# One core, one launch: a wavelet tokenizer, attention and 16 experts; the tokenizer's steps are spread over other ticks, its row parts are copied by VectorE's multiplication, and the layer norms' normalise runs on ScalarE

## The chip, the cores and the metric

The kernel runs on one core of a Trainium2 chip. The metric is the device time of one launch in microseconds (us), the median of several runs. A core has five engines that run their own instruction lists in order and wait for each other by semaphores: TensorE (PE; its weight loads are PEld), VectorE (DVE), ScalarE (ACT), GpSimd (POOL) and SyncE (SP, which here only issues DMAs).

## What is computed

Sixteen images of 256x256 pass through one transformer layer. B is 16, a row of an image is a token (S = 256 tokens of D = 256 channels).

```python
# tokenizer, per image: three levels of Haar analysis, gates, synthesis
for _ in range(3):
    cur, h, v, d = dwt2(cur); details.append((h, v, d))
rec = cur * sigmoid(cur.reshape(B, -1) @ Wa + ba)[:, :, None]
for (h, v, d), (Wd, bd) in zip(reversed(details), det_params):
    w = softmax(stack([h, v, d]).reshape(B, -1) @ Wd + bd)
    rec = idwt2(rec, h * w[:, 0], v * w[:, 1], d * w[:, 2])
# layer
h = rec
h = h + attention(layernorm(h))      # 16 heads of 16 channels, causal
h = h + experts(layernorm(h))        # router with hidden 128, 16 experts of 512, top 32 of each image
layernorm(x) = (x - mean) / sqrt(var + 1e-5)
```

## The kernel before, in words

The program has two blocks, one after the other. The first (`front`) does the tokenizer, both layer norms, the attention and the routing of the first eight images for all 16 images. The second (`experts`) goes through 32 units of an expert and half of the images, and is almost only matmuls.

`front` is a software pipeline written by hand. Every engine has a function `ticks` that walks through the same numbered ticks; a table of offsets (L174 to L178) says at which tick after its image's start a step runs, `due(t, off)` gives the image `b` whose step it is, and an image starts every 12 ticks. So in the steady part each tick does one of 12 pieces for several images at once. Here **place** p means the tick's number modulo 12; in places 0 to 11 PE makes the 12 score pieces of one image (`scores`), then the 12 pieces for the exponentials of an earlier image (`exp_scores`), ACT exponentiates each (`exps`, L778) and rounds it to half precision (`probs_hi`, L785), POOL subtracts (`probs_lo`, L337), PE multiplies with V (`times_v`, L606), and DVE takes the maximum of each score piece (`max_scores`, L930 and L934) and sums the outputs (`outputs`, L948). There is no other order than these tables and the order of the `if` lines within one tick.

The tokenizer's steps of one image, with their offset names and their places before:

- HA, places 9 to 11, POOL: three column Haar steps (`halves`, L351/L352) into the tile `col_parts`; its input comes by an SP DMA (`rows_in`).
- TP, place 0, PE: `row_parts` (L614), a 128x512 matmul of the column parts into a PSUM tile. In the same place ACT copies that tile to `scaled_parts` (`parts_left`, L804).
- PR, place 1, DVE: `products` (L1065) multiplies the row parts with two planes of gate weights; it waits for ACT's copy.
- SU and PL, places 2 and 3, DVE: `part_sums` (L1070, L1072) and `level_parts` (L1077).
- ZP, place 4, PE: `level_sums` (L619), a matmul with ones. ZA, place 5, DVE: `gate_args` (L1081 to L1085). EZ, place 6, ACT: `gate_exp` (L797). GA and SG, places 7 and 8, DVE: `gate_weights`, `seg_scales` (L1089 to L1099). SC, place 9, ACT: `scale_parts` (L809), four pieces.
- SP_, place 10, PE: `row_synthesis` (L624). SY, place 11, DVE: `col_synthesis` (L1106 to L1120), which gives the image's rows in `hacc`.

The score pieces, `row_parts`, `level_sums` and `row_synthesis` share two PSUM tiles (`SR`) in turn: each of them waits until DVE has read what was written two turns before (`free_ring`). On DVE, `gate_args`, `col_synthesis` and `products` stand at the head of a tick, ahead of `outputs` and `max_scores`; on ACT, `gate_exp` and `scale_parts` stand at the head of a tick, ahead of `exps`.

The layer norm of an image (LN1 ahead of the attention, starting at place 0; LN2 ahead of the experts, starting at place 6) takes seven ticks: statistics on DVE (L963, L968), a power on POOL (`rstd`, L330/L332), four small steps on DVE (L972 to L985), and `normalise` (L990), two instructions of 128x256 on DVE, at place 7 for LN1 and place 0 for LN2. Its result goes to PE's transposes (L715, L755), LN2's also by an SP DMA to DRAM (L510).

Projections: q at PE places 6 and 7, k at 8 and 9, v at 0 and 1 (L532); their bias copies on ACT are `q_hi` at place 8 and `k_hi` at place 10 (L793), the rests on DVE `q_lo` at place 9 and `k_lo` at place 11 (L940).

Of the kernel before, what the change touches and what calls it, by code (L numbers as in the profile page):

```python
# [165 lines left out]
def front(nc, x, Wa, ba, Wd, bd, Wq, Wk, Wv, bq, bk, bv, rw1, WT, hacc, rh, q_dram, k_dram, hn_dram, out, ident, identb, maskS,  # L166
# [10 lines left out]
    TK = LN1 - 15  # L177
    HA, TP, PR, SU, PL, ZP, ZA, EZ, GA, SG, SC, SP_, SY = 0, 3, 4, 5, 6, 7, 8, 9, 10, 11, 12, 13, 14  # L178
# [3 lines left out]
    with ExitStack() as ctx:  # L182
# [14 lines left out]
        yp = [[sb(f"rstd_pow{n}_{i}", [P, 2]) for i in range(2)] for n in range(2)]  # L197
        Xr = sb("x_rows", [P, 2, D])
# [4 lines left out]
        ones = sb("ones", [P, P])  # L203
# [13 lines left out]
        with ExitStack() as first:  # L217
# [30 lines left out]
        yy = [[DP[:, 292 + 4 * n + 2 * i:294 + 4 * n + 2 * i] for i in range(2)] for n in range(2)]  # L248
# [69 lines left out]
        def _(g):  # L318
# [89 lines left out]
            G.memset(ones[:], 1.0).then_inc(const0, 1)  # L408
# [20 lines left out]
        def _(sp):  # L429
# [42 lines left out]
            def ticks(t0, t1):  # L472
                for t in range(t0, t1):
# [46 lines left out]
        def _(pe):  # L520
# [95 lines left out]
            def level_sums(b):  # L616
                bank = free_ring("sums", b)
                pe.wait_ge(part_done, b + 1)
                pe.matmul(bank[:, 0:8], ones[:], pl[:].rearrange("p l o -> p (l o)"), start=True, stop=True).then_inc(z_ps, 1)  # L619

            def row_synthesis(b):
                bank = free_ring("synthesis", b)
                pe.wait_ge(scaled, 4 * (b + 1))
                pe.matmul(bank[:], QaT[:], Ts[:], start=True, stop=True).then_inc(syn_ps, 1)  # L624

            def ticks(t0, t1):
                for t in range(t0, t1):
# [81 lines left out]
                    if r == 0:  # L709
                        pe.wait_ge(ln1_done, b + 1)  # L710
# [36 lines left out]
                    if r == 0:  # L747
                        pe.wait_ge(ln2_done, b + 1)
# [18 lines left out]
        def _(act):  # L767
# [154 lines left out]
        def _(v):  # L922
# [42 lines left out]
            def ln_aggr(n, b):  # L965
                v.wait_ge(ln[n], 8 * b + 2)
# [602 lines left out]
```

## Time and profile before

| | us |
|---|---|
| median of 3 runs (1115.25 to 1119.46) | 1118.27 |
| the profiled execution's own time | 1120.55 |
| its span, first to last instruction | 1118.8 |
| the block `front`, until PE's first matmul of the experts | 537.18 |
| PE busy over the span | 986.2 (88%) |

The page of the profile gives busy times, a timeline in 40 slices, the DMA queues, the chain that ended last and the costliest groups. The other views that are used below: the busy times and the granted clock of TensorE in stretches of time, the list of who waited for whom, the timeline (instructions in order of time), and the groups of instructions by line. In the timeline and the groups "out<-in" names tiles, with buffer numbers left out; a bracket at a row's end tells how long the engine sat idle ahead of it and which instruction released it.

### The profile page before, as it was taken

Reading aid. Unit: us, or ns where it says so; the run is one execution under the profiler, and the core shown is the slowest. Engines: PE = TensorE matmul, PEld = TensorE weight load, DVE = VectorE, ACT = ScalarE, POOL = GpSimd, SP = SyncE. Lnnn points to the kernel's source line nnn. Section 1 sums busy time; section 2 is a strip of 40 time slices with the busy share of each in tenths; the row PEclk is TensorE's granted clock in tenths of the full one; section 3 lists DMA queues with packets and bytes.
Section 4 is the critical chain, followed back from the end, with each engine's and each line's share of the span. In section 5 each row is a group of like instructions: output and inputs, shape, how many; then the busy total and the mean of one; then the engine's idle time right before and its main releaser. Section 6 shows DMA issues by size and latency. Waiting matters only on the chain.

```text
span 1118.8 us, 19512 instructions
## 1 busy us (share of the span) xinstructions
PE 986.2 (88%) x6966; PEld 827.9 (74%) x6966; DVE 668.2 (60%) x1650; ACT 605.7 (54%) x1164; POOL 724.1 (65%) x708
## 2 busy tenths in 40 slices
PE   3567888888887889886799999999999999999996
PEld 1346766666666667664688888888888888888885
DVE  4678888878888777667745444453544535444441
ACT  2222666757677688787444444444444544445442
POOL 5642577767777768898376657575565756657544
PEclk9987999989999889898999999999999999999998
DMA  3097766676667667621254654455554554555333
GB/s 94 22 175 120 111 115 125 125 124 125 124 125 125 115 115 140 100 88 44 98 117 77 142 118 81 113 104 110 107 91 114 108 108 95 101 117 104 72 52 38
DMA packets 103833, 116.92 MB, mean 105 GB/s; under 512 B 11380, under 2 KB 91448, under 8 KB 103736
## 3 DMA queue, kind: packets, MB, share of 16 engines
q1 hardware_dynamic: 77344, 81.04, 34.7%
q0 software_dynamic: 24576, 33.57, 18.5%
q8 instruction: 56, 0.92, 0.4%
q10 hardware_dynamic: 1816, 1.06, 0.3%
q14 instruction: 41, 0.34, 0.1%
HBM read 73.16 MB, written 41.94 MB: 103 GB/s over the span
## 4 chain that ended last, share of the span: by engine, by line
PE 48%; POOL 1%; DVE 1%; issue 1%; ACT 0%; DMA 0%; POOLq 0%; DVEq 0%
PE y_ps L1420 15%; PE gate_ps L1398 15%; PE value_ps L1398 15%; PE xT_ps L1381 2%; POOL out L1353 1%; POOL x_rows L1343 0%; DVE hidden_lo L1502 0%; DMA x_rows<-normed_scratch,slot_row 0%; DVE xg_lo L1498 0%; DVE top_index_f L1533 0%; DVE top_index L126 0%; DVE hidden L1512 0%; ACT L1463 0%; DVE top L122 0%; DVE work L128 0%
## 5 line engine op out<-in xcount | busy, mean ns | idle before, releaser
L1353 POOL DMA_INDIRECT out<-y_rows,slot_row x128 | 204.8, 1600 | 176.3 <-ACT y_rows L1456 146.1
L337 POOL TENSOR_TENSOR probs_k<-probs_full,probs_k 128x512 f16<-128x512 f32 x192 | 221.6, 1161 | 88.3 <-ACT probs_k L785 86.4
L1512 DVE TENSOR_TENSOR hidden<-silu_g,value_ps 128x512 f32<-128x512 f32 x128 | 88.1, 688 | 294.1 <-PE value_ps L1398 160.9
L1463 ACT ACTIVATE silu_g<-gate_ps 128x512 f32<-128x512 f32 x128 | 76.6, 598 | 271.2 <-PE gate_ps L1398 271.2
L778 ACT ACTIVATE probs_full<-scoresT_ps,log 128x512 f32<-128x512 f32 x192 | 131.7, 686 | 105.1 <-PE scoresT_ps L577 67.2
L1343 POOL DMA_INDIRECT x_rows<-normed_scratch,slot_row x124 | 135.8, 1095 | 42.5 <-issue 37.2
L1420 PE MATMUL y_ps<-w_hi,hidden_hi 128*128 128x256 f32 x512 | 144.8, 283 | 1.2 <-DVE hidden_lo L1502 1.1
L1420 PE MATMUL y_ps<-w_hi,hidden_lo 128*128 128x256 f32 x512 | 144.5, 282 | 0.0
L1420 PE MATMUL y_ps<-w_lo,hidden_hi 128*128 128x256 f32 x512 | 144.4, 282 | 0.0
L785 ACT ACTIVATE probs_k<-probs_full 128x512 f16<-128x512 f32 x192 | 120.0, 625 | 0.0
L1398 PE MATMUL gate_ps<-xg_hi,w_hi 128*128 128x512 f32 x256 | 103.2, 403 | 1.2 <-DVE xg_lo L1498 1.2
L1398 PE MATMUL gate_ps<-xg_lo,w_hi 128*128 128x512 f32 x256 | 100.5, 393 | 0.0
L1398 PE MATMUL value_ps<-xg_hi,w_lo 128*128 128x512 f32 x256 | 100.4, 392 | 0.0
L1398 PE MATMUL gate_ps<-xg_hi,w_lo 128*128 128x512 f32 x256 | 100.4, 392 | 0.0
L1398 PE MATMUL value_ps<-xg_hi,w_hi 128*128 128x512 f32 x256 | 100.3, 392 | 0.0
L1398 PE MATMUL value_ps<-xg_lo,w_hi 128*128 128x512 f32 x256 | 100.3, 392 | 0.0
L1420 PEld LDWEIGHTS y_ps<-w_hi,hidden_hi 128*128 128x128 f32 x512 | 97.2, 190 | 2.9 <-DVE hidden_lo L1502 1.6
L1420 PEld LDWEIGHTS y_ps<-w_lo,hidden_hi 128*128 128x128 f32 x512 | 97.3, 190 | 1.3
L934 DVE TENSOR_REDUCE row_max<-scores_ps 128x2 f32<-128x512 f32 x128 | 85.6, 670 | 21.1 <-PE scores_ps L561 21.1
L1420 PEld LDWEIGHTS y_ps<-w_hi,hidden_lo 128*128 128x128 f32 x512 | 97.3, 190 | 0.0
L1448 ACT ACTIVATE hidden_hi<-hidden 128x512 fp32r<-128x512 f32 x128 | 80.1, 626 | 18.0 <-DVE hidden L1512 18.0
L1502 DVE TENSOR_TENSOR hidden_lo<-hidden,hidden_hi 128x512 fp32r<-128x512 f32 x128 | 89.2, 697 | 0.1
(253 smaller groups left out, 2404.6 us busy)
## 6 DMA issues: line engine op xcount, KB each, us to landing
w_raw<-in_L_ffn_w SPq DMA_DIRECT2D x48, 512.0 KB, 4.1
q_stack<-q_scratch SPq DMA_DIRECT2D x96, 128.0 KB, 5.1
k_stack<-k_scratch SPq DMA_DIRECT2D x96, 128.0 KB, 8.0
x_rows<-in_x SPq DMA_DIRECT2D x16, 256.0 KB, 3.0
q_scratch<-q_hi SPq DMA_DIRECT2D x16, 256.0 KB, 2.2
q_scratch<-q_lo SPq DMA_DIRECT2D x16, 256.0 KB, 2.6
k_scratch<-k_hi SPq DMA_DIRECT2D x16, 256.0 KB, 2.2
k_scratch<-k_lo SPq DMA_DIRECT2D x16, 256.0 KB, 3.1
```

Source lines behind the costliest of these rows:

```text
L337: G.tensor_tensor(probs(b, 1, n), pf[N % 4][:].rearrange("p (a q) -> p a q", a=4 if n % 3 == 2 else 2), probs(b, 0, n), ALU.subtract).then ...
L778: A.activation(pf[N % 4][:], TR[n % 2][:], ACT.Exp, bias=shift[:], scale=float(HD) ** -0.5).then_inc(exp_done, 1)
L785: A.activation(probs(b, 0, n), pf[N % 4][:].rearrange("p (a q) -> p a q", a=4 if n % 3 == 2 else 2), ACT.Copy).then_inc(pa_done, 1)
L934: V.tensor_reduce(m[:, 1, 2 * j:2 * j + 2], ring("scores", b, n)[:].rearrange("p (a k) -> p a k", a=2), AX.X, ALU.max).then_inc(s_left, 1)
L1343: G.indirect_dma_start(out=xr[U % 2][:, j, :], out_offset=None, in_=hn_dram, in_offset=bass.IndirectOffsetOnAxis(ap=sel.idx[:, c, j, e:e + ...
L1353: G.indirect_dma_start(out=rows, out_offset=bass.IndirectOffsetOnAxis(ap=sel.idx[:, c, j, e:e + 1], axis=0), in_=ys[U % 2][:, j, :], in_of ...
L1398: ins = pe.matmul(bank[ft % 2][:], w[m][wi][:, kt * F + ft * P:kt * F + (ft + 1) * P], xg[U % 2][xi][:, kt, :], start=(n == 0), stop=(n == 5))
L1420: ins = pe.matmul(YP[st // 2][:, st % 2, :], hp[hi_][:, ft, st * P:(st + 1) * P], w[2][wi][:, ft * D:(ft + 1) * D], start=(ft == 0 and st ...
L1448: A.activation(hp[0][:, ft, :], hf[ft % 2][:], ACT.Copy).then_inc(hh_done, 1)
L1463: A.activation(sg[ft % 2][:], GP[ft % 2][:], ACT.Silu).then_inc(silu_done, 1)
L1502: V.tensor_tensor(hp[1][:, ft, :], hf[ft % 2][:], hp[0][:, ft, :].bitcast(F32), ALU.subtract).then_inc(hl_done, 1)
L1512: V.tensor_tensor(hf[ft % 2][:], sg[ft % 2][:], VP[ft % 2][:], ALU.mult).then_inc(hf_done, 1)
```

## The change

Five things are edited; the functions on PE, POOL and SP compute what they did.

```diff
-    TK = LN1 - 15
-    HA, TP, PR, SU, PL, ZP, ZA, EZ, GA, SG, SC, SP_, SY = 0, 3, 4, 5, 6, 7, 8, 9, 10, 11, 12, 13, 14
+    TK = LN1 - 16
+    HA, TP, PR, SU, PL, ZP, ZA, EZ, GA, SG, SC, SP_, SY = 0, 5, 6, 6, 7, 9, 9, 10, 11, 12, 13, 15, 15
...
-        YP = sb("col_parts", [P, 2, 2 * D])
-        Ts = sb("scaled_parts", [P, 2 * D])
-        Vw = sb("gate_weights", [P, 2, 2 * D])
+        YP = sb("col_parts", [P, 3, 2 * D])
+        Ts = YP[:, 2, :]
+        VT = sb("gate_weights", [P, 3, 2 * D])
+        Vw, ones = VT[:, 0:2, :], VT[:, 2, 0:P]
...
+            def normalise(n, b, dst, done):
+                act.wait_ge(ln[n], 9 * (b + 1))
+                for tt in range(2):
+                    A.activation(dst[:, tt, :], hacc[:, tiles(b), :][:, tt, :], ACT.Identity, bias=nm[n][b % 2][:, tt:tt + 1],
+                                 scale=yy[n][b % 2][:, tt:tt + 1]).then_inc(done, 1)
...
-            def parts_left(b):
-                act.wait_ge(t_ps, b + 1)
-                if b:
-                    act.wait_ge(syn_done, b)
-                    act.wait_ge(s_left, RG["synthesis", b - 1, 0] + 1)
-                A.activation(Ts[:], ring("parts", b)[:], ACT.Copy).then_inc(t_left, 1)
...
-            def normalise(n, b, dst, done):
-                v.wait_ge(ln[n], 8 * b + 8)
-                for tt in range(2):
-                    ins = V.scalar_tensor_tensor(dst[:, tt, :], hacc[:, tiles(b), :][:, tt, :], mv[n][b % 2][:, tt, 0:1],
-                                                 yy[n][b % 2][:, tt:tt + 1].broadcast_to([P, D]), ALU.subtract, ALU.mult)
-                ins.then_inc(done, 1)
+            def ln_shift(n, b):
+                v.wait_ge(ln[n], 9 * b + 8)
+                V.scalar_tensor_tensor(nm[n][b % 2][:], mv[n][b % 2][:, :, 0], -1.0, yy[n][b % 2][:], ALU.mult, ALU.mult).then_inc(ln[n], 1)
...
             def products(b):
-                v.wait_ge(t_left, b + 1)
+                v.wait_ge(t_ps, b + 1)
...
-                V.tensor_tensor(YP[:], ring("parts", b)[:].rearrange("p (o n) -> p o n", o=1).broadcast_to([P, 2, 2 * D]), Vw[:],
+                V.tensor_tensor(YP[:], ring("parts", b)[:].rearrange("p (o n) -> p o n", o=1).broadcast_to([P, 3, 2 * D]), VT[:],
                                 ALU.mult).then_inc(s_left, 1)
```

- The offsets. By places: the column Haar steps move from 9 to 11 to 8 to 10, `row_parts` from 0 to 1, `products` from 1 to 2, `level_sums` on PE from 4 to 5, `row_synthesis` from 10 to 11. The other steps keep their places.
- The order within a tick. DVE's `gate_args` and `col_synthesis` move from the head of a tick to its end, behind the score maximum, the rests and the layer norms; ACT's `gate_exp` and `scale_parts` likewise, behind `exps`, `probs_hi`, the copies of q, k and v and the others.
- The row parts. ACT's copy is gone; `products` multiplies by a third plane that is all ones and so writes the copy itself, 128x1536 in place of 128x1024 elements, and waits for PE alone.
- The layer norms. `normalise` runs on ACT as scale times input plus bias, at place 8 for LN1 (a tick later than before) and at place 1 for LN2 (likewise), behind `probs_hi` and ahead of the projections' copies. DVE adds one small instruction for the bias, `ln_shift`; `rstd` is kept in SBUF in place of PSUM.
- The waits that count the layer norms' steps follow.

How the change moves instructions, at the three places that matter. On ACT, from the second half of place 8 to place 10, where the tokenizer's scaling and the copies of q and k stand (`hn` is the layer norm's result; a tile of the scores' exponentials has buffer numbers behind its name). Before:

```order
L785 ACTIVATE probs_k_0_0<-probs_full 128x512
L793 ACTIVATE q_hi<-mix_a_ps,bqk 128x256 x2
L892 ACTIVATE v_ones<-v_rest 128x32x16
L809 ACTIVATE scaled_parts<-scaled_parts,seg_scale 128x64 x2
L809 ACTIVATE scaled_parts<-scaled_parts,seg_scale 128x128
L809 ACTIVATE scaled_parts<-scaled_parts,seg_scale 128x256
L778 ACTIVATE probs_full<-scoresT_ps,log 128x512
L785 ACTIVATE probs_k_0_0<-probs_full 128x512
L778 ACTIVATE probs_full<-scoresT_ps,log 128x512
L785 ACTIVATE probs_k_0_0<-probs_full 128x512
L793 ACTIVATE k_hi<-mix_b_ps,bqk 128x256 x2
```

The same stretch in the change (line numbers are those of the changed file):

```order
L786 ACTIVATE probs_k_0_0<-probs_full 128x512
L799 ACTIVATE hn<-hacc,neg_mean_rstd_0,rstd_0 128x256 x2
L794 ACTIVATE q_hi<-mix_a_ps,bqk 128x256 x2
L897 ACTIVATE v_ones<-v_rest 128x32x16
L779 ACTIVATE probs_full<-scoresT_ps,log 128x512
L786 ACTIVATE probs_k_0_0<-probs_full 128x512
L809 ACTIVATE col_parts<-col_parts,seg_scale 128x64 x2
L809 ACTIVATE col_parts<-col_parts,seg_scale 128x128
L809 ACTIVATE col_parts<-col_parts,seg_scale 128x256
L779 ACTIVATE probs_full<-scoresT_ps,log 128x512
L786 ACTIVATE probs_k_0_0<-probs_full 128x512
L794 ACTIVATE k_hi<-mix_b_ps,bqk 128x256 x2
```

The two normalise instructions stand ahead of `q_hi`, and the scaling stands behind one more exponential and its rounding.

On DVE, from the end of `col_synthesis` (its last instruction writes `hacc`) to `products`. Before:

```order
L1120 TENSOR_TENSOR hacc<-scaled_parts,scores_ps 128x256
L948 TENSOR_REDUCE vector_ps<-out_ps 128x128
L950 RECIPROCAL rden<-out_ps 128x8
L934 TENSOR_REDUCE row_max<-scores_ps 128x2
L940 SCALAR_TENSOR_TENSOR k_lo<-mix_b_ps,bqk,k_hi 128x256 x2
L981 TENSOR_TENSOR vector_ps<-vector_ps,rstd_pow_0 128x2
L930 TENSOR_REDUCE row_max<-scores_ps 128x4
L963 BN_STATS stats_1<-hacc 128x6 x2
L985 SCALAR_TENSOR_TENSOR vector_ps<-vector_ps,rstd_pow_0 128x2
L990 SCALAR_TENSOR_TENSOR hn<-hacc,mean_var_0,vector_ps 128x256 x2
L957 TENSOR_TENSOR attn_norm<-vector_ps,rden 128x2x64
```

In the change:

```order
L1126 TENSOR_TENSOR hacc<-col_parts,scores_ps 128x256
L938 TENSOR_REDUCE row_max<-scores_ps 128x4
L971 BN_STATS stats_0<-hacc 128x6 x2
L993 SCALAR_TENSOR_TENSOR rstd_1<-vector_ps,rstd_pow_1 128x2
L997 SCALAR_TENSOR_TENSOR neg_mean_rstd_1<-mean_var_1,rstd_1 128x2
L965 TENSOR_TENSOR attn_norm<-vector_ps,rden 128x2x64
L938 TENSOR_REDUCE row_max<-scores_ps 128x4
L976 BN_AGGR mean_var_0<-stats_0 128x2 x2
L1071 TENSOR_TENSOR col_parts<-scores_ps,gate_weights 128x1536
```

`outputs`, the maximum of place 11 and `k_lo` now stand ahead of `col_synthesis`, the normalise is gone, and the product comes one score maximum later.

On PE, the stretch of places 4 and 5 with the matmul of the level sums. Before, where it stands at the end of place 4's score piece:

```order
L715 MATMUL mix_a_ps<-ident,hn 128x128 x4
L559 MATMUL scores_ps<-k_stack,q_stack 128x256 x2
L561 MATMUL scores_ps<-maskS,identb 128x2x128
L619 MATMUL scores_ps<-level_sums,ones 128x8
L575 MATMUL scoresT_ps<-q_stack,k_stack 128x512
L577 MATMUL scoresT_ps<-maskT,identb 128x2x128
```

In the change it stands behind place 5's:

```order
L560 MATMUL scores_ps<-k_stack,q_stack 128x256 x2
L562 MATMUL scores_ps<-maskS,identb 128x2x128
L620 MATMUL scores_ps<-level_sums,gate_weights 128x8
L576 MATMUL scoresT_ps<-q_stack,k_stack 128x512
L578 MATMUL scoresT_ps<-maskT,identb 128x2x128
L756 MATMUL mix_b_ps<-ident,hn 128x128 x4
```

It is one score piece later on PE, while DVE's `level_parts`, whose result it reads, keeps its place 3.

## Rows read from the trace of the kernel before

**Rows 1.** Page, part 1: busy us, share of the span, instructions of each engine.

```profile
PE 986.2 (88%) x6966; PEld 827.9 (74%) x6966; DVE 668.2 (60%) x1650; ACT 605.7 (54%) x1164; POOL 724.1 (65%) x708
```

**Rows 2.** Stretches from one `row_parts` to the next; length, busy, clock, DMA; ten in all.

```profile
core 0: us, PE busy (x) PEld busy (x) DVE busy (x) ACT busy (x) POOL busy (x), PEclk, DMA share, GB/s
...
287.71:316.02 28.31, 23.61 (x224) 18.64 (x225) 22.98 (x71) 19.71 (x40) 21.27 (x26) 0.94 0.69 124
...
342.97:369.91 26.94, 22.19 (x224) 17.95 (x225) 23.00 (x72) 19.71 (x40) 21.28 (x26) 0.99 0.70 120
...
sum 277.35, PE 232.76 PEld 185.97 DVE 226.15 ACT 194.66 POOL 206.71; mean PE 23.28 PEld 18.60 DVE 22.62 ACT 19.47 POOL 20.67
```

**Rows 3.** Who waited for whom, 342.97 to 369.91: us, times, longest.

```profile
PE scores_ps L614 <- POOL col_parts L352: 2.1, 1, 2.1
DVE col_parts L1065 <- ACT scaled_parts L804: 2.1, 1, 2.1
...
PE scores_ps L619 <- DVE level_sums L1077: 1.7, 1, 1.7
...
PE scores_ps L624 <- ACT scaled_parts L809: 0.9, 1, 0.9
```

**Rows 4.** Stretches ahead of and from a `row_parts`: length, busy times, clock, DMA.

```profile
286.00:287.50 1.50, 0.00 (x0) 0.00 (x0) 1.50 (x5) 0.46 (x2) 1.50 (x3) 1.00 0.14 48
287.70:290.50 2.80, 2.79 (x6) 1.40 (x7) 1.13 (x4) 0.00 (x0) 0.98 (x1) 0.50 1.07 250
```

**Rows 5.** Timeline, 339 to 356: start us, us, engine, line; DVE and one PE row.

```profile
339.31 0.42 DVE L1120 TENSOR_TENSOR hacc<-scaled_parts,scores_ps 128x256 f32<-128x256 f32 x1
...
340.78 0.87 DVE L940 SCALAR_TENSOR_TENSOR k_lo<-mix_b_ps,bqk,k_hi 128x256 fp32r<-128x256 f32 x2
...
343.17 0.87 DVE L990 SCALAR_TENSOR_TENSOR hn<-hacc,mean_var,vector_ps 128x256 f32<-128x256 f32 x2
343.96 0.28 DVE L957 TENSOR_TENSOR attn_norm<-vector_ps,rden 128x128 f32<-128x128 f32 x1
...
353.28 0.15 DVE L1081 TENSOR_TENSOR vector_ps<-scores_ps,bias_dif 128x8 f32<-128x8 f32 x1
...
354.08 0.57 DVE L948 TENSOR_REDUCE vector_ps<-out_ps 128x128 f32<-128x384 f32 x1 [0.25 <-PE out_ps L606]
...
354.67 0.64 DVE L934 TENSOR_REDUCE row_max<-scores_ps 128x2 f32<-128x512 f32 x1
...
355.05 0.48 PE L559 MATMUL scores_ps<-k_stack,q_stack 96*128 96x256 f32 x2
```

**Rows 6.** Timeline, 359 to 369, ACT and DVE.

```profile
359.83 0.69 ACT L778 ACTIVATE probs_full<-scoresT_ps,log 128x512 f32<-128x512 f32 x1 [0.58 <-PE scoresT_ps L577]
...
364.74 0.22 DVE L1106 COPY scaled_parts<-scores_ps 128x64 f32<-128x64 f32 x1 [0.53 <-PE scores_ps L624]
...
365.10 0.69 ACT L778 ACTIVATE probs_full<-scoresT_ps,log 128x512 f32<-128x512 f32 x1 [0.55 <-PE scoresT_ps L577]
...
366.21 0.83 ACT L793 ACTIVATE k_hi<-mix_b_ps,bqk 128x256 fp32r<-128x256 f32 x2
366.24 0.41 DVE L1120 TENSOR_TENSOR hacc<-scaled_parts,scores_ps 128x256 f32<-128x256 f32 x1
```

**Rows 7.** Groups by line and shape, whole span: count, busy us, mean ns, idle before.

```profile
L1065 DVE TENSOR_TENSOR col_parts<-scores_ps,gate_weights 128x1024 f32<-128x1024 f32 x16 | 19.5, 1220 | 25.1 <-ACT scaled_parts L804 24.6 <-issue 0.5
L1193 DVE TENSOR_TENSOR v_rest<-mix_a_ps,bv_bcast 128x512 f32<-128x512 f32 x16 | 10.9, 679 | 0.0
L985 DVE SCALAR_TENSOR_TENSOR vector_ps<-vector_ps,rstd_pow 128x2 f32<-128x2 f32 x32 | 5.0, 158 | 0.2
L809 ACT ACTIVATE scaled_parts<-scaled_parts,seg_scale 128x256 f32<-128x256 f32 x16 | 8.0, 499 | 0.0
```

**Rows 8.** Timeline of the third image in the pipeline's filling: ACT's copy of the row parts.

```profile
43.30 0.60 ACT L804 ACTIVATE scaled_parts<-scores_ps 128x512 f32<-128x512 f32 x1 [4.26 <-DVE hacc L1120]
```

**Rows 9.** Timeline near the end of `front`: one of PE's routing matmuls.

```profile
524.82 1.36 PEld L647 LDWEIGHTS scores_ps<-router_hidden,rw_shifted 128*128 128x128 f32 x4 [2.78 <-ACT router_hidden L832]
```

More of the change, by code:

```diff
@@ L197, in front @@
         yp = [[sb(f"rstd_pow{n}_{i}", [P, 2]) for i in range(2)] for n in range(2)]
+        yy = [[sb(f"rstd{n}_{i}", [P, 2]) for i in range(2)] for n in range(2)]
+        nm = [[sb(f"neg_mean_rstd{n}_{i}", [P, 2]) for i in range(2)] for n in range(2)]
         Xr = sb("x_rows", [P, 2, D])
-        YP = sb("col_parts", [P, 2, 2 * D])
-        Ts = sb("scaled_parts", [P, 2 * D])
-        Vw = sb("gate_weights", [P, 2, 2 * D])
+        YP = sb("col_parts", [P, 3, 2 * D])
+        Ts = YP[:, 2, :]
+        VT = sb("gate_weights", [P, 3, 2 * D])
+        Vw, ones = VT[:, 0:2, :], VT[:, 2, 0:P]
         Qa, QaT = sb("row_haar", [P, P]), sb("row_haar_T", [P, P])
-        ones = sb("ones", [P, P])
         lmask = sb("level_mask", [P, 4, 8])
@@ L247, in front @@
         ww = [DP[:, 288 + 2 * n:290 + 2 * n] for n in range(2)]
-        yy = [[DP[:, 292 + 4 * n + 2 * i:294 + 4 * n + 2 * i] for i in range(2)] for n in range(2)]
         part = DP[:, 300:316].rearrange("p (o s) -> p o s", o=2)
@@ L407, in _ @@
                             pattern=[[-1, P]], channel_multiplier=1).then_inc(const_done, 1)
-            G.memset(ones[:], 1.0).then_inc(const0, 1)
+            G.memset(VT[:, 2, :], 1.0).then_inc(const0, 1)
             G.memset(maskS[:], 0.0).then_inc(const0, 1)
@@ L618, in level_sums @@
                 pe.wait_ge(part_done, b + 1)
-                pe.matmul(bank[:, 0:8], ones[:], pl[:].rearrange("p l o -> p (l o)"), start=True, stop=True).then_inc(z_ps, 1)
+                pe.matmul(bank[:, 0:8], ones, pl[:].rearrange("p l o -> p (l o)"), start=True, stop=True).then_inc(z_ps, 1)
             def row_synthesis(b):
@@ L623, in row_synthesis @@
                 pe.wait_ge(scaled, 4 * (b + 1))
-                pe.matmul(bank[:], QaT[:], Ts[:], start=True, stop=True).then_inc(syn_ps, 1)
+                pe.matmul(bank[:], QaT[:], Ts, start=True, stop=True).then_inc(syn_ps, 1)
             def ticks(t0, t1):
@@ L865, in ticks @@
                         probs_hi(b, r)
+                    b, r = due(t, LN1 + 8)
+                    if r == 0:
+                        if b:
+                            act.wait_ge(xT_ps, b)
+                        normalise(0, b, hn1, ln1_done)
+                    b, r = due(t, LN2 + 7)
+                    if r == 0:
+                        if b:
+                            act.wait_ge(hT_ps, b)
+                            act.wait_ge(hn_out, 16 * b)
+                        normalise(1, b, hn2, ln2_done)
                     b, r = due(t, XT + 1)
@@ L902, in ticks @@
                         A.activation(rh[:, b * S:(b + 1) * S], MA[:, 0, :], ACT.Copy).then_inc(rh_done, 1)
-                    b, r = due(t, TK + TP)
+                    b, r = due(t, TK + EZ)
                     if r == 0:
-                        parts_left(b)
+                        gate_exp(b)
+                    b, r = due(t, TK + SC)
+                    if r == 0:
+                        scale_parts(b)
             for i, w in enumerate((Wq, Wk, Wv)):
@@ L965, in ln_aggr @@
             def ln_aggr(n, b):
-                v.wait_ge(ln[n], 8 * b + 2)
+                v.wait_ge(ln[n], 9 * b + 2)
                 for tt in range(2):
@@ L1160, in ticks @@
                         products(b)
-                    b, r = due(t, TK + ZA)
-                    if r == 0:
-                        gate_args(b)
-                    b, r = due(t, TK + SY)
-                    if r == 0:
-                        col_synthesis(b)
                     b, r = due(t, EX + 7)
@@ L1210, in ticks @@
                     if r == 7:
-                        if b:
-                            v.wait_ge(xT_ps, b)
-                        normalise(0, b, hn1, ln1_done)
+                        ln_shift(0, b)
                     b, r = due(t, LN2)
@@ L1227, in ticks @@
                         ln_rstd(1, b)
-                        if b:
-                            v.wait_ge(hT_ps, b)
-                            v.wait_ge(hn_out, 16 * b)
-                        normalise(1, b, hn2, ln2_done)
+                        ln_shift(1, b)
                     b, r = due(t, EX + 8)
@@ L1240, in ticks @@
                         level_parts(b)
+                    b, r = due(t, TK + ZA)
+                    if r == 0:
+                        gate_args(b)
+                    b, r = due(t, TK + SY)
+                    if r == 0:
+                        col_synthesis(b)
                     b, r = due(t, TK + GA)
```

33 lines of the change are left out of this document (14 added, 19 removed).

## The prediction
> **What bounds the kernel now.** Read the page's busy times first: PE has 88% of the span, DVE 60%, ACT 54%, POOL 65% [rows 1]. That is a mean over two blocks. `experts` is nearly all of PE and the diff leaves it alone, so only `front` (537.18 us) can change, and there the mean hides a chain.
>
> Next, stretches from one `row_parts` to the next, one image each [rows 2]: ten of them take 277.35 us, 27.74 each. In an undisturbed one, 26.94 us long, no engine is full: DVE works 23.00, PE 22.19, POOL 21.28, ACT 19.71. So the end is set by waits, and the list of waits for that stretch says which [rows 3]. PE stands still 2.1 us ahead of `row_parts` (for POOL's Haar step), 1.7 ahead of `level_sums` (for DVE's `level_parts`) and 0.9 ahead of `row_synthesis` (for ACT's scaling). These three are 4.7 of the 4.75 us that PE idles. DVE stands 2.1 at `products` for ACT's copy. All are steps of the tokenizer, issued so shortly after what they need that an in-order engine stops on them.
>
> Third, the clock. Ahead of a `row_parts` PE is busy 0.00 of 1.50 us at clock 1.00; the 2.8 us from the matmul on are granted 0.50, that is 1.2 GHz in place of 2.4 [rows 4]. The stretch that holds such a fall takes 28.31 us against 26.94 [rows 2]: a fall costs 1.37 us. The mean is 0.79 above the undisturbed 26.95 (27.74 − 26.95), 0.6 of a fall per image.
>
> **The chain in legs.** I cut the undisturbed interval where one engine hands on to the next, by the timeline. Leg 1 is DVE, from the end of `col_synthesis` (339.31 + 0.42 = 339.73) to the end of the score maximum of place 5 (354.67 + 0.64 = 355.31): 15.58 us [rows 5]. Leg 2 is PE, to ACT's exponential of place 8 at 359.83: 4.52. Leg 3 is ACT (scaling), PE (`row_synthesis`) and DVE, to the next end of `col_synthesis`, 366.24 + 0.41 = 366.65: 6.82 [rows 6]. Sum 26.92.
>
> **The change, leg by leg.**
>
> *Leg 1* loses: the sums, maximum and `k_lo` that stood behind `col_synthesis` and now stand ahead of it, 341.65 − 339.73 = 1.92 [rows 5]; DVE's wait for ACT's copy, 2.1 [rows 3]; `gate_args` with the wait behind it, from 353.28 to 354.08 = 0.80, now behind the maximum of place 5; the normalise pair, 343.96 − 343.17 = 0.79 [rows 5]. It gains the longer product: 1220 ns for 1024 columns and 679 for 512 give 1.06 ns per column [rows 7], so 512 more cost 0.54; as bounds, nothing and a whole 0.68. And it gains `ln_shift`, nearest to the 128x2 step of 158 ns [rows 7], 0.16. 15.58 − 5.61 + 0.70 = **10.67**.
>
> *Leg 2.* In this interval the score matmul of place 6 starts at 355.05, before that maximum ended (355.31) [rows 5], because the tokenizer's matmuls have shifted the turns of the two shared tiles. With `level_sums` moved to the end of place 5 the PE work from there to the exponential is the same, 359.83 − 355.05 = 4.78, but starts behind the maximum: **4.78**.
>
> *Leg 3.* ACT from that exponential to the end of `k_hi` takes 366.21 + 0.83 − 359.83 = 7.21, of which 0.55 is a wait for scores that PE, no longer stopped, gives sooner [rows 6]. The normalise pair now stands ahead of `q_hi`. No row shows it; the nearest is `k_hi`, the same shape with one pointer operand, 0.83 a pair [rows 6], and the scaling piece of 499 ns [rows 7]. I take 1.0, bounds 0.8 and 1.2. Then `k_lo`, 0.87, which waits for `k_hi`, and behind it `col_synthesis`: 366.65 − 364.74 = 1.91 [rows 6]. 7.21 − 0.55 + 1.0 + 0.87 + 1.91 = **10.44**.
>
> Sum 10.67 + 4.78 + 10.44 = **25.9** us at full clock, against 26.95. Thus of the 5.6 us that leg 1 sheds most only changes place: `col_synthesis` now stands behind `k_lo`, and ACT's pile (normalise, `q_hi`, ones of v, exponential, scaling, exponential, `k_hi`) is what is late next. DVE will wait at `q_lo` and `k_lo`.
>
> ScalarE's price has a page. By the Trainium skill, "ScalarE: Activation LUTs", section "What ACT_TABLE_LOAD costs", an activation is 186 ns and 0.833 per element, 93 more for each pointer operand; with one pointer and 256 elements that gives 492, and the row has 499. With two it would give 585, less 93 of overlap: a pair of 1.08 and an interval 0.08 longer than mine. The same page's "Rules for kernel authors" puts multiplication and addition on VectorE, against this edit. By it, with the pair left on DVE, the sum would be 0.63 more in leg 1 (0.79 less `ln_shift`) and 1.0 less in leg 3, or 25.5: the normalise's move would cost 0.4 per image inside a change that gains.
>
> *The waits that go.* `row_parts` comes two ticks after the last Haar step in place of one, `level_sums` two after `level_parts`: 2.1 + 1.7 of PE's idle [rows 3]. What idle is left (25.9 − 22.2 = 3.7) lies in front of score pieces and `row_synthesis`, in pieces I estimate at under 1 us. The falls that were seen follow the long stops [rows 4], so most should go; I keep 0.3 of the 0.79. **26.2** per image, a gain of 1.54, over ten images −15.4. POOL's and SP's lists are unchanged but for the Haar steps, which move one tick earlier; POOL has 5.7 us spare per image [rows 2], so I cost that at nothing. If that cover fails, PE waits at `row_parts` as now.
>
> *Filling (before the ten).* The chain runs image by image through all engines; there ACT's copy waits 4.26 us for DVE and isn't what ends last [rows 8], so its removal gives at most its 0.60. Product +0.54, normalise about even. I take −1, bounds −5 and +3.
>
> *Draining (after them).* ACT is on the path to the end of `front`: a routing matmul waits 2.78 us for ACT's `router_hidden` [rows 9]. LN2's pairs of 1.0 land there: +2, bounds 0 and +4.
>
> Sum: −15.4 − 1 + 2 = −14.4. The profiled execution took 1120.55, 2.28 above the median 1118.27. 1120.55 − 14.4 = 1106.2 in its terms, **1104** as a median.
>
> **The rivals.** What a measurement of this kernel can tell from no change is about 0.5%, 5.6 us.
>
> *The legs have slack.* If ACT's pile overlaps with DVE's legs, not behind them, the fullest engine bounds. DVE's 23.00 [rows 2] less two pairs of 0.79, plus 0.54 and two shifts of 0.16, is 22.3, PE's 22.19; with 1.7 of friction, half of the 3.5 to 4 that is idle now, 24, a gain of 3.7 × 10: 1118 − 37 = **1081**. For it: the normalise of place 8 concerns another image than the scaling. Against: ACT is in order, and `k_lo` needs the `k_hi` behind all of it. 0.14.
>
> *Given back.* The waits reappear: the pile on ACT is 1.2 per pair, `row_synthesis` still waits for scaling that now stands behind an exponential and its rounding, a fall per two images remains, draining +4. Interval 25.9 + 0.2 + 0.6 + 0.7 = 27.4, times ten −3.4, +4 and −1: about **1118**, no change. 0.19.
>
> *Slower: the clock.* The three long stops become many short ones, at each score piece. Should the clock fall twice per image, the interval is 25.9 + 2 × 1.37 = 28.6, +8.6 over ten, with filling and draining +9.6: **1128**. It decides from (27.74 − 25.9)/1.37 = 1.3 falls per image. Against it: the fall in the rows follows a stop of 1.5 us, and no row shows one after short stops. 0.09. By the Trainium skill, "TensorE: Matmul & The Clock Gate", section "A second HAM failure mode: psum-queue depth-cycling", frequent micro-idles between groups of matmuls did make a clock oscillate; no trace here shows that at this spacing, and by that rule this rival would be the forecast.
>
> **How the numbers follow.** My forecast, interval 25.3 to 27.0, has 0.58: 1095 to 1112. With slack 0.14, given back 0.19 (0.02 of it slower than 5.6 us, 0.02 faster), clock 0.09. Faster by over 0.5%: 0.58 + 0.14 + 0.02 = 0.74; slower 0.09 + 0.02 = 0.11; same 0.15. The range, 1086 to 1119, takes in the forecast, two thirds of 'given back' (0.13) and the slower third of 'slack' (0.05), and leaves out the rest and the clock's.
>
> **What would show it.** Right: intervals near 26, at clock near 1.00 in most; no PE wait at `row_parts` on POOL nor at `level_sums` on DVE, no DVE wait at `products` on ACT; ACT's work per image 0.6 down for the copy and 2.0 up for two pairs, about 21.1; DVE's about 22.3; DVE waiting at `q_lo` or `k_lo` for ACT. The product should read about 1.76 us for 1536 columns, a normalise instruction 0.5 to 0.6. Wrong: PE's idle per image still near 4.7, whichever line it names; clock 0.9 or less without long stops; a filling or a draining longer by more than 5; or no DVE wait on ACT at all, with intervals near 24.

## The result and the profile after

| | before | change |
|---|---|---|
| median, us (4 runs each) | 1116.89 (1115.25 to 1119.46) | 1088.54 (1086.65 to 1089.29) |
| ratio to before | 1 | 0.9742, 95% interval 0.9716 to 0.9767 |
| span of the profiled execution | 1118.8 | 1086.5 |
| `front`, until PE's first matmul of the experts | 537.18 | 505.71 |

The change is faster by 28 us, 2.6%: the way that was forecast, inside the range, and twice the 14 us of the forecast. `experts` is nearly as it was (581.6 us before, 580.8 after).

Since `row_parts` itself moved, images are counted here by VectorE's `v_rest` (L1193, place 2 in both kernels), the bias sum of an image's v. The page's busy times of the change:

```profile
PE 976.4 (90%) x6966; PEld 818.1 (75%) x6966; DVE 657.7 (61%) x1618; ACT 625.1 (58%) x1212; POOL 724.6 (67%) x708
```

ScalarE has 19 us more and VectorE 10.5 less [rows 1]. Stretches from one `v_rest` to the next in the change, columns as in [rows 2]: the first image, the fourth, the fifth and the twelfth.

```profile
60.84:77.28 16.44, 12.64 (x65) 10.22 (x65) 12.42 (x38) 5.82 (x14) 7.92 (x12) 0.79 1.02 184
116.56:143.06 26.50, 22.88 (x219) 18.20 (x218) 21.05 (x59) 19.39 (x40) 19.61 (x24) 0.94 0.69 115
143.06:168.76 25.70, 22.75 (x219) 18.21 (x218) 22.40 (x70) 20.58 (x42) 21.36 (x27) 0.93 0.79 128
...
321.84:347.35 25.51, 22.93 (x226) 18.20 (x224) 22.33 (x69) 20.96 (x45) 21.34 (x26) 1.00 0.74 126
```

From the sixth image to the last before the draining every interval is 25.50 to 25.53 us at a clock of 1.00; before, at full clock, 26.94 [rows 2], and falls of the clock came on top. Only the fourth and fifth still hold a fall. The first interval of the filling is 16.44; before it was 20.77 at a clock of 0.75:

```profile
60.59:81.36 20.77, 13.86 (x66) 11.41 (x66) 12.99 (x40) 5.33 (x13) 10.16 (x15) 0.75 1.09 182
```

Who waited for whom, 291.94 to 317.46 of the change (us, times, longest):

```profile
DVE k_lo L948 <- ACT k_hi L794: 1.4, 1, 1.4
DVE q_lo L948 <- ACT q_hi L794: 1.2, 1, 1.2
...
PE scores_ps L560 <- DVE row_max L938: 0.5, 1, 0.5
...
PE scores_ps L625 <- ACT col_parts L809: 0.5, 1, 0.5
...
PE scores_ps L620 <- DVE row_max L942: 0.3, 1, 0.3
```

The three long stops of [rows 3] are gone. VectorE now waits for ScalarE at the rests of q and k, as the pile on ScalarE was expected to make it. The timeline of that image, from one end of `col_synthesis` to the next:

```profile
290.74 0.41 DVE L1126 TENSOR_TENSOR hacc<-col_parts,scores_ps 128x256 f32<-128x256 f32 x1
...
293.53 1.72 DVE L1071 TENSOR_TENSOR col_parts<-scores_ps,gate_weights 128x1536 f32<-128x1536 f32 x1
...
300.86 0.63 DVE L942 TENSOR_REDUCE row_max<-scores_ps 128x2 f32<-128x512 f32 x1
...
306.36 0.69 ACT L779 ACTIVATE probs_full<-scoresT_ps,log 128x512 f32<-128x512 f32 x1 [0.73 <-PE scoresT_ps L578]
...
307.46 1.08 ACT L799 ACTIVATE hn<-hacc,neg_mean_rstd,rstd 128x256 f32<-128x256 f32 x2
...
313.04 0.83 ACT L794 ACTIVATE k_hi<-mix_b_ps,bqk 128x256 fp32r<-128x256 f32 x2
...
313.91 0.88 DVE L948 SCALAR_TENSOR_TENSOR k_lo<-mix_b_ps,bqk,k_hi 128x256 fp32r<-128x256 f32 x2 [1.44 <-ACT k_hi L794]
...
316.26 0.41 DVE L1126 TENSOR_TENSOR hacc<-col_parts,scores_ps 128x256 f32<-128x256 f32 x1
```

The prediction's legs can be read off: 291.15 to 301.49 is 10.34 (predicted 10.67), to 306.36 4.87 (4.78), to 316.67 10.31 (10.44). Sum 25.52, against 25.9.

Where the 32.3 us between the two profiled executions lie:

| stretch | before | after | difference | predicted |
|---|---|---|---|---|
| start to the first `v_rest` | 60.59 | 60.84 | +0.25 | |
| filling, to the 4th | 64.63 | 55.72 | −8.91 | −1 (−5 to +3) |
| nine intervals, to the 13th | 252.38 | 230.79 | −21.59 | 9 × −1.54 = −13.9 |
| draining, to the experts | 159.58 | 158.36 | −1.22 | +2, less a tenth interval's 1.5 |
| `experts` | 581.62 | 580.79 | −0.83 | 0 |

### The profile page after: what moved, and what is told of

Read it like the earlier page. It is cut to its first block, busy times and chain, and to the rows that moved or that the text cites. A ratio compares the mean times of both kernels' runs of the same rounds, so it can differ in the third digit from the quotient of the medians.

```text
span 1086.5 us, 19513 instructions
## 1 busy us (share of the span) xinstructions
PE 976.4 (90%) x6966; PEld 818.1 (75%) x6966; DVE 657.7 (61%) x1618; ACT 625.1 (58%) x1212; POOL 724.6 (67%) x708
## 4 chain that ended last, share of the span: by engine, by line
PE 49%; POOL 2%; DVE 1%; issue 1%; ACT 0%; DMA 0%; POOLq 0%; DVEq 0%
PE y_ps L1421 16%; PE gate_ps L1399 15%; PE value_ps L1399 15%; PE xT_ps L1382 2%; POOL out L1354 1%; POOL x_rows L1344 1%; DVE hidden_lo L1503 0%; DMA x_rows<-normed_scratch,slot_row 0%; DVE xg_lo L1499 0%; DVE top_index L126 0%; DVE top_index_f L1534 0%; DVE hidden L1513 0%; ACT L1464 0%; DVE top L122 0%; DVE work L128 0%
```

## The experiments

All twelve in one table; the rows of before and of the change for comparison. Each ratio is to the runs of before made beside it, whose medians lay between 1116.89 and 1119.24. "First" is the first interval of the filling and "steady" the interval of the later images, both from one profiled execution each; "clock" is the granted clock of the steady intervals.

| kernel | median, us | ratio to before | first | steady | clock |
|---|---|---|---|---|---|
| before | 1116.89 | 1 | 20.77 | 26.93 to 29.74 | 0.88 to 1.00 |
| the change | 1088.54 | 0.9742 (0.9716 to 0.9767) | 16.44 | 25.51 | 1.00 |
| e1, normalise on VectorE | 1092.12 | 0.9760 (0.9711 to 0.9810) | 16.44 | 25.89 | 1.00 |
| e7, the same, rstd in PSUM | 1086.63 | 0.9715 (0.9689 to 0.9740) | 16.59 | 25.36 | 1.00 |
| e2, ticks only | 1092.89 | 0.9759 (0.9709 to 0.9810) | 19.82 | 25.59 | 1.00 |
| e8, the same, rstd in PSUM | 1093.01 | 0.9777 (0.9738 to 0.9817) | 17.36 | 25.58 | 1.00 |
| e3, LN1's normalise in place 0 | 1082.25 | 0.9670 (0.9619 to 0.9720) | 16.43 | 24.86 | 1.00 |
| e10, both normalise later, copy by ScalarE | 1089.99 | 0.9740 (0.9708 to 0.9772) | 16.89 | 25.60 | 1.00 |
| e11, e3 and v's second conversion later | 1081.71 | 0.9686 (0.9655 to 0.9717) | 15.91 | 24.86 | 1.00 |
| e12, e3 and k's rest last | 1086.61 | 0.9711 (0.9686 to 0.9737) | 20.76 | 24.86 | 1.00 |
| e4, Haar steps two ticks later | 1105.33 | 0.9860 (0.9804 to 0.9916) | 20.76 | 26.30 or 27.31 | 1.00 or 0.94 |
| e6, k's rest last | 1090.25 | 0.9742 (0.9712 to 0.9772) | 20.54 | 25.09 | 1.00 |
| e5, before with k's rest first | 1155.60 | 1.0329 (1.0299 to 1.0360) | 19.42 | 30.8 | 0.89 |
| e9, before with the Haar steps a tick earlier | 1097.90 | 0.9827 (0.9800 to 0.9854) | 20.80 | 24.92 or 26.49 | 1.00 or 0.94 |

**e9: one tick of the Haar steps.**

```diff
-    TK = LN1 - 15
-    HA, TP, PR, SU, PL, ZP, ZA, EZ, GA, SG, SC, SP_, SY = 0, 3, 4, 5, 6, 7, 8, 9, 10, 11, 12, 13, 14
+    TK = LN1 - 16
+    HA, TP, PR, SU, PL, ZP, ZA, EZ, GA, SG, SC, SP_, SY = 0, 4, 5, 6, 7, 8, 9, 10, 11, 12, 13, 14, 15
```

> The kernel before with GpSimd's column Haar steps one tick earlier (places 8 to 10) and nothing else moved. It takes away one of PE's three stops, the 2.1 us at row_parts. Chain theory: VectorE's wait at products behind it goes from 2.1 to below 1, the interval falls from 26.95 by 1 to 2, to 25 to 26; the stop of 1.7 at level_sums stays. Clock theory of the prediction: falls follow long stops, and with one long stop of two left half of the intervals keep a clock of 0.94 and 1.4 us. Rival, falls go with all of PE's gaps together: none is left. Time 1095 to 1108.

Two neighbouring intervals, the waits in the first of them, and ScalarE's copy with the product behind it:

```profile
202.62:227.54 24.92, 22.22 (x226) 17.95 (x224) 23.09 (x71) 19.70 (x41) 21.27 (x25) 1.00 0.79 140
227.54:254.04 26.50, 23.81 (x226) 19.16 (x225) 23.26 (x72) 19.95 (x41) 21.37 (x25) 0.94 0.74 132
```

```profile
PE scores_ps L619 <- DVE level_sums L1077: 1.7, 1, 1.7
...
PE scores_ps L624 <- ACT scaled_parts L809: 0.9, 1, 0.9
```

```profile
223.92 0.59 ACT L804 ACTIVATE scaled_parts<-scores_ps 128x512 f32<-128x512 f32 x1
224.54 1.22 DVE L1065 TENSOR_TENSOR col_parts<-scores_ps,gate_weights 128x1024 f32<-128x1024 f32 x1
```

This one tick takes off 1.7% where the whole change takes off 2.6%; between the profiled executions it is 24.3 us of 32.3, 20.9 of it in the nine steady intervals and 3.5 in the draining. The filling is as before, with a first interval of 20.80. At full clock the interval is 24.92, 2.02 below before's 26.94 and also below the change's 25.51. And VectorE's wait at `products`, 2.1 us before [rows 3], is gone although ScalarE still makes the copy: there is no bracket at the product's row. That wait was put down to ScalarE because its copy came last; what was late was POOL, whose Haar step held `row_parts` and with it the copy.

**e2, e8, e10: the copy.** In e2 and e8 the change has its ticks and order only; e8 also has `rstd` in PSUM as before. The edit that the three share, with the tick of ScalarE's copy:

```diff
+                    b, r = due(t, TK + TP)
+                    if r == 0:
+                        parts_left(b)
...
-                V.tensor_tensor(YP[:], ring("parts", b)[:].rearrange("p (o n) -> p o n", o=1).broadcast_to([P, 3, 2 * D]), VT[:],
+                V.tensor_tensor(YP[:, 0:2, :], ring("parts", b)[:].rearrange("p (o n) -> p o n", o=1).broadcast_to([P, 2, 2 * D]), Vw,
```

> The change with only its ticks and its order within a tick: normalise on VectorE as in the kernel before, the row parts copied by ScalarE again and the product 1024 wide. Chain theory: ScalarE's copy stands at the end of place 1, so VectorE waits about 1.6 us at products and saves 0.5 on the product; with the normalise's 0.4 the interval comes to about 26.2 and the time to about 1095. Rival, the copy was hidden or nearly so: interval 25.0 to 25.3, 1082 to 1086. Second rival, the copy by VectorE and the normalise on ScalarE carry most of the gain: interval above 27, time above 1105.

> Only the ticks and the order within a tick of the change: row parts copied by ScalarE, product 1024 wide, normalise on VectorE with rstd in PSUM, all as in the kernel before. Chain theory: the interval falls below that of the same kernel with rstd in SBUF (25.59) by 0.9, to about 24.7, so that the ticks alone give more in the steady part than the whole change (25.51); the filling's first interval stays near 19.8; time about 1083. Rival, the copy and the normalise on other engines carry part of the gain: interval above 25.5, time above 1090.

e10 puts LN1's normalise in place 0 (`LN1 + 8` becomes `LN1 + 12`), LN2's in place 3 (`LN2 + 7` becomes `LN2 + 9`), and makes the copy by ScalarE.

> The change with LN1's normalise on ScalarE in place 0 and LN2's in place 3, and the row parts copied by ScalarE again (product 1024 wide). With LN1 alone moved the interval is 24.86. Chain theory: the product saves 0.5 in leg 1, and the copy no longer has LN2's pair ahead of it, so that VectorE waits 0.6 at most: 24.4 to 24.9. Rival, ScalarE's copy bounds as in the runs with ticks only: 25.5.

Three kernels with quite different VectorE loads (24.6, 23.0 and 22.5 us per interval) have the same interval, 25.58 to 25.60: e2 came out below its 26.2, e8 missed its 24.7, and the rival of e10 held. VectorE's wait for the copy in one steady interval of e8, and in one of e10:

```profile
DVE col_parts L1076 <- ACT col_parts L811: 0.6, 1, 0.6
```

```profile
DVE col_parts L1081 <- ACT col_parts L811: 1.0, 1, 1.0
```

In these two ScalarE's copy may be what bounds; it wasn't taken apart further. In e2, where VectorE works 24.6 of the 25.58, that wait doesn't occur, so its equal interval has another cause. The copy by VectorE is worth 0.22 per image (e8 to e7), not a saved 2.1.

**e1, e7, e3, e11: the normalise.** e1 takes both pairs back to VectorE:

```diff
-                        ln_shift(0, b)
+                        if b:
+                            v.wait_ge(xT_ps, b)
+                        normalise(0, b, hn1, ln1_done)
...
```

> The change with both layer norms' normalise back on VectorE, in the ticks where they stood before (LN1 in place 7, LN2 in place 0), and without the small bias step. Chain theory: leg 1 gets 0.63 us longer (a pair of 0.79 less the bias step 0.16), leg 3 gets 1.08 shorter (ScalarE's pair ahead of q's copy), so the steady interval falls from 25.52 to about 25.1 and the time by 4 us, to about 1084. Rival, VectorE bounds and each microsecond on it counts: the interval rises by 0.6 to 1.4, 26.1 to 26.9, and the time to 1095 to 1103.

e7 also puts `rstd` back into PSUM:

```diff
-        yy = [[sb(f"rstd{n}_{i}", [P, 2]) for i in range(2)] for n in range(2)]
...
+        yy = [[DP[:, 292 + 4 * n + 2 * i:294 + 4 * n + 2 * i] for i in range(2)] for n in range(2)]
```

> The change with both normalise steps on VectorE and their scale (rstd) in PSUM, as in the kernel before. In the earlier run with rstd left in SBUF one such instruction took 0.90 us in place of 0.48, so that run's VectorE pair was 1.72, not 0.79. Chain theory: leg 1 +0.63, leg 3 -1.08, the interval falls to 25.0 to 25.1, the time to 1083 to 1085, and one instruction reads 0.48. Rival, the tile's place doesn't matter, the contention is with the source rows: still 0.9 and 25.9. Second rival, VectorE bounds: above 25.5.

Groups of one shape, of e1, of e7, and of the change:

```profile
L991 DVE SCALAR_TENSOR_TENSOR hn<-hacc,mean_var,rstd 128x256 f32<-128x256 f32 x64 | 52.7, 862 | 2.3
```

```profile
L991 DVE SCALAR_TENSOR_TENSOR hn<-hacc,mean_var,vector_ps 128x256 f32<-128x256 f32 x64 | 27.8, 475 | 2.3
```

```profile
L799 ACT ACTIVATE hn<-hacc,neg_mean_rstd,rstd 128x256 f32<-128x256 f32 x64 | 34.7, 592 | 5.2 <-DVE neg_mean_rstd L997 5.2
...
L1071 DVE TENSOR_TENSOR col_parts<-scores_ps,gate_weights 128x1536 f32<-128x1536 f32 x16 | 27.6, 1725 | 0.6 <-DVE bias_dif L1063 0.6
```

Of the two pairs of an image only LN2's stands in leg 1. In e1 it takes 1.41 us (LN1's, behind leg 1, takes 2.04), in e7 0.87:

```profile
294.02 1.41 DVE L991 SCALAR_TENSOR_TENSOR hn<-hacc,mean_var,rstd 128x256 f32<-128x256 f32 x2
```

```profile
291.76 0.87 DVE L991 SCALAR_TENSOR_TENSOR hn<-hacc,mean_var,vector_ps 128x256 f32<-128x256 f32 x2
```

Cut as above, leg 1 is 11.69 in e1 and 11.17 in e7 for the change's 10.34, and leg 3 is 9.33 and 9.35 for 10.31. So both missed the interval that was expected: e1, at 25.1, because the pair on VectorE was priced at 0.79; e7, at 25.0 to 25.1, because leg 1 grew by 0.83 for 0.63 and leg 3 shrank by 0.96 for 1.08. The two differ by 0.54 in that pair and by 0.53 in the interval, which is what the legs say. In the steady part the normalise's move to ScalarE thus costs 0.15 per image (e7); the times of e7 and of the change are not clear of each other, for their intervals overlap.

> The change with LN1's normalise on ScalarE four ticks later, in place 0 in place of place 8; nothing else. Chain theory: it leaves leg 3's pile ahead of q's and k's copies (two instructions, 1.08 us) and lands where ScalarE waits 2.5 us for scores, so the interval falls by about 1.0 to 24.5 and the time by about 10 us, to 1078. Rival, PE's own work of 22.9 with its small gaps bounds: interval 25.2 or more, at most 3 us gained. In either case VectorE's waits of 1.2 at q's rest and 1.4 at k's rest go or shrink.

The edit is `due(t, LN1 + 8)` to `due(t, LN1 + 12)`: the pair leaves ScalarE's pile ahead of `q_hi` and lands where ScalarE waits for scores. 25.51 to 24.86, two thirds of the leg's 1.0, and 6 us: with e11 the lowest time measured here. e11 shortens the pile further:

> The change with LN1's normalise in place 0 and ScalarE's second conversion of v (0.66 us, place 8) behind k's copy in place 10. Chain theory: ScalarE's pile ahead of k's copy is 0.66 shorter, VectorE's last wait of 0.9 at k's rest goes, the interval falls from 24.86 by 0.5 to 0.7, to about 24.2, the time to about 1076. Rival, the pile no longer bounds, PE's order does: within 0.2 of 24.86.

Its rival held: 24.86 again, and 24.86 also in e12 below. The pile on ScalarE had stopped being the bound at 24.86. What is, no run here settled; VectorE works 23.2 of the 24.86 us there, PE 22.7.

**e6, e12, e5: K's way through DRAM.** e6 is the change with k's rest behind `col_synthesis`:

```diff
                     if r == 0:
                         col_synthesis(b)
+                    b, r = due(t, KP + 3)
+                    if r == 0:
+                        parts_lo(b, 1, MB, k_hi, kf, k_lo)
...
```

> The change with one edit: k's rest stands behind col_synthesis in place 11, as it did before. Filling theory as above: the first interval rises from 16.4 to 19 to 21. Chain theory for the steady part: col_synthesis no longer stands behind a wait of 1.4 us for ScalarE and the rest's 0.87, which comes back in leg 1; the interval falls by 1.0 to 1.5, to 24.0 to 24.5, and the time by 6 to 12 in all, to about 1078. Rival, PE's own order with 22.9 of work bounds: the interval stays above 25.

> The change with LN1's normalise in place 0 and k's rest behind col_synthesis. Chain theory: with the wait of 0.9 at k's rest out of the way the interval falls from 24.86 by up to 0.9; the filling's first interval rises from 16.4 to about 20.5 because K is stored 2 us later, as in the run with that edit alone. Net time between 1078 and 1084. Rival: interval unchanged, time about 1086.

> The kernel before with one edit: on VectorE k's rest (k_lo) stands ahead of col_synthesis in place 11. It asks what the change's order does for the filling. Theory that the filling gained because K reaches the stacks through DRAM earlier: the first image's K is stored 2.4 us earlier, PE's stop of 3.0 us ahead of the first scores shrinks, and the interval from the first to the second image falls from 20.8 to 16.5 to 18.5. Rival, the filling gained by the tokenizer's other steps: it stays above 20. In the steady part col_synthesis now waits for ScalarE's k copy and stands behind the rest, about 2.3 us more in leg 3, so the intervals come to 29 and the time to about 1135 in either case.

The first image's store of k's rest to DRAM (SPq is SP's queue) and PE's first score matmul, which needs K back from there (the profile names no releaser for that stop, "issue"; in the kernel the matmul waits for the loads of q and k); of before, of the change, of e6:

```profile
59.16 0.47 SPq L435 DMA_DIRECT2D k_scratch<-k_lo  x1
...
74.72 0.63 PE L552 MATMUL scores_ps<-k_stack,q_stack 96*128 96x128 f32 x4 [3.02 <-issue]
```

```profile
56.72 0.47 SPq L436 DMA_DIRECT2D k_scratch<-k_lo  x1
...
71.00 0.63 PE L553 MATMUL scores_ps<-k_stack,q_stack 96*128 96x128 f32 x4
```

```profile
58.60 0.47 SPq L436 DMA_DIRECT2D k_scratch<-k_lo  x1
...
74.23 0.63 PE L553 MATMUL scores_ps<-k_stack,q_stack 96*128 96x128 f32 x4 [3.51 <-issue]
```

In the change K is stored 2.4 us earlier and PE doesn't stop; with k's rest last it is stored late again, PE stops 3.5 us, and the first interval goes from 16.44 to 20.54 (e12: 16.43 in e3 to 20.76). The whole filling, from the first `v_rest` to the fourth, of the change and of e6:

```profile
60.84:116.56 55.72, 45.66 (x262) 36.53 (x262) 47.85 (x131) 22.06 (x51) 21.47 (x33) 0.88 0.92 161
```

```profile
60.67:124.20 63.53, 49.62 (x262) 40.09 (x262) 48.49 (x132) 22.17 (x51) 21.47 (x33) 0.81 0.86 143
```

That one edit gives back 7.8 us of the filling (e12: 7.2, from e3's 56.55 to 63.71). In the steady part e6 gains 0.42 per image, less than the 1.0 to 1.5 expected, and e12 nothing: both times their rivals held.

Over all kernels of the table: stops of 0 to 1.9 us there go with first intervals of 15.9 to 17.4, stops of 2.5 to 3.7 with 19.8 to 20.8. PE's clock over that interval is 0.79 or 0.80 in the first group and 0.67 to 0.75 in the second, e2's 0.83 apart. e5 is the exception: its stop is 0.64 and its first interval 19.42, so in the order of before an early K isn't enough. Nor is an early store in the change's order: in e2 K is stored at 55.92 and PE stops 2.9 us all the same, with a filling of 62.76, and no run says why K comes late there. e5's steady part is worse than expected, 30.8 for 29, at a clock of 0.89, and its time is 1155.60 for about 1135. In e4 the stop of 2.5 goes with another order: the load of the next image's rows was issued at 59.95, just ahead of K's loads in SP's queue.

**e4: a stop brought back.**

```diff
-    HA, TP, PR, SU, PL, ZP, ZA, EZ, GA, SG, SC, SP_, SY = 0, 5, 6, 6, 7, 9, 9, 10, 11, 12, 13, 15, 15
+    HA, TP, PR, SU, PL, ZP, ZA, EZ, GA, SG, SC, SP_, SY = 2, 5, 6, 6, 7, 9, 9, 10, 11, 12, 13, 15, 15
```

> The change with GpSimd's column Haar steps two ticks later (places 10 to 0), so that row_parts in place 1 comes right behind the last of them as it did before. This brings back one stop of PE, at row_parts, of about 2 us. Theory that clock falls follow a long stop: a clock of 0.94 in most intervals, each 1.4 us longer for it, interval 26.5 to 28, time 1098 to 1113. Rival, the falls came from something else: granted clock stays at 1.00, and the interval grows by the stop alone, by 0 to 2.

The edit brought back a stop of 0.35 us, not of 2, and yet the clock fell in four of the seven last steady intervals. The time lies in the range of the theory of long stops, but not for its reason. PE's idle ahead of three matmuls, and the stretches (columns as before) in which the clock goes:

```profile
274.94 0.36 PE L533 MATMUL mix_a_ps<-WvT_hi,xT_hi 128*128 128x256 f32 x1 [0.42 <-ACT router_hidden L907]
...
276.28 0.66 PE L553 MATMUL scores_ps<-k_stack,q_stack 96*128 96x128 f32 x4 [0.39 <-DVE hacc L1126]
...
277.52 1.71 PE L615 MATMUL scores_ps<-col_parts,row_haar 128*128 128x512 f32 x2 [0.35 <-POOL col_parts L353]
```

```profile
276.00:277.00 1.00, 0.72 (x5) 0.60 (x5) 1.00 (x3) 0.00 (x0) 1.00 (x2) 1.00 0.97 265
277.00:278.00 1.00, 0.65 (x2) 0.30 (x2) 0.97 (x4) 0.00 (x0) 1.00 (x3) 0.93 1.16 243
278.00:279.00 1.00, 1.00 (x3) 0.34 (x1) 1.00 (x3) 0.00 (x0) 0.49 (x1) 0.50 1.15 124
```

No stop of PE in that interval is longer than 0.5 us. The change has the first two of these and not the third, and its clock stays at 1.00. But the third stop alone doesn't decide: the three intervals of e4 that keep their clock have all three as well. One of them:

```profile
251.24 1.10 PE L615 MATMUL scores_ps<-col_parts,row_haar 128*128 128x512 f32 x2 [0.36 <-POOL col_parts L353]
```

```profile
252.00:253.00 1.00, 1.00 (x20) 0.58 (x19) 1.00 (x4) 0.26 (x1) 0.21 (x1) 1.00 1.15 143
```

And at full clock e4's interval is 26.30, 0.79 above the change's; a stop of 0.35 doesn't explain that, and it stays open.

## Why the forecast was half of it

The direction and the bounds of the kernel were read rightly: only `front` moved, the three stops went, VectorE waits for ScalarE at q and k, the product reads 1.72 us (1.76 foretold), a normalise instruction 0.59, and the interval came out at 25.51 for 25.9. The size failed at four terms of the sum.

- **The filling: −1, bound −5; measured −8.9.** This is the step that failed outright. "The chain runs image by image through all engines" was read for ScalarE's copy alone. The change lets `k_lo` stand ahead of `col_synthesis`, and the prediction counted that edit only as VectorE's work (the 1.92 of leg 1 and the 0.87 of leg 3), not as an earlier store of K by SP. e6 and e12 show its share: with `k_lo` last the filling is 7.8 and 7.2 us longer, of 8.9, 4.1 and 4.3 of it in the first interval. That it works by K's way through DRAM fits PE's stops ahead of the first scores, but e5 and e2 show that an early store alone doesn't do it; what else has to hold stays open.
- **The clock: 0.79 lost before, 0.3 kept; by these marks 1.10 lost before (28.04 less 26.94) and 0.13 kept.** It is a gain of 0.97 per image for 0.49. Keeping 0.3 had no row behind it; from the sixth image on none is left.
- **The legs: 25.9 for 25.51**, mostly leg 1, 0.33 too long. PE's own work was kept at 22.2; it reads 22.93 in the change, so that PE idles 2.6 per image and not 3.7.
- **Draining: +2; measured −1.2.** The price itself held: with normalise on VectorE (e7) the draining is 156.39, 2.0 less than with it on ScalarE. What the rest of the change gains there (3.2 in e7, against before's 159.58) was left out; e9's one tick alone gives 3.5.

In sum the steady part gave 2.40 per image for 1.54. The forecast of it rests on a working that gave credit to the wrong owner: the 2.1 us "wait for ACT's copy" went with e9's one tick, with ScalarE still copying. e9 also shows that the rest of the change lengthens the chain, from 24.92 to 25.51, and pays by ending the clock's falls (every other interval in e9) and by the filling.

Of the rivals, "the legs have slack" (24) was nearest in time, 1081, but not in cause: the change's interval has the legs' length, and e3 shows the pile of ScalarE on the chain. The clock's rival didn't come in the change; in e4 it did, and its ground for being unlikely, that no row showed a fall after short stops, was a gap in the rows. By the Trainium skill, "TensorE: Matmul & The Clock Gate", section "A second HAM failure mode: psum-queue depth-cycling", frequent micro-idles between groups of matmuls made a clock oscillate. e4's trace agrees in part: with idles of 0.35 to 0.42 us the granted clock goes to 0.50 in four intervals, and with the same idles it stays at 1.00 in three.

## What to carry to other kernels

When a list of waits names an engine, look at what that engine was waiting for: VectorE's wait for ScalarE's copy was POOL's lateness, and one tick of POOL's step was worth two thirds to three quarters of a five-part change. Count for a moved step whose DMA it lets go earlier, above all where a pipeline fills: the place of `k_lo` was worth 7 to 8 us there. After such a change, look for the new pile: moving LN1's normalise by four ticks on ScalarE gave 6 us more.

## What the runs showed of the hardware

- The same stop of PE of 1.7 us (ahead of `level_sums`) stands in every interval of e9 from the fifth image on, and the clock falls behind every other one only, at 1.57 us each (26.49 less 24.92). A stop is a risk of a fall, not a fall.
- The same VectorE instruction of 128x256 takes 0.475 us on average with one operand in PSUM (e7, 0.468 to 0.482) and 0.862 with all of them in SBUF (e1, 0.471 to 1.444). And the small bias step, 128x2, takes 0.16 us, or lasts until POOL's instruction beside it ends. In e11 it ends with POOL's subtraction, at 262.65 to 262.68:

```profile
261.67 1.01 DVE L998 SCALAR_TENSOR_TENSOR neg_mean_rstd<-mean_var,rstd 128x2 f32<-128x2 f32 x1
```

```profile
260.37 2.28 POOL L338 TENSOR_TENSOR probs_k<-probs_full,probs_k 128x512 f16<-128x512 f32 x2
```

This agrees with the Trainium skill, "SBUF — State Buffer", section "Who interferes with whom": a VectorE instruction with two inputs in SBUF contends with a GpSimd instruction that reads SBUF, and the later one waits. A scale kept in PSUM, as the kernel before had it, is out of that.
